# A two-layer graph network on one core: `chosen` laid out edge by edge, and the weighting of rows moved ahead of the next one-hots

## Chip, cores, metric

The kernel runs on one core of a Trainium2 chip. The time is the device time of one execution in microseconds (us); several executions are made and the median is given. The program has 166440 instructions.

## The reference

A graph with 18750 nodes of 64 features and 318750 edges (`src`, `dst`), sorted by one end. The features are normalized and clipped at zero, two layers of a denoising graph convolution follow, and input and layer outputs are added up. One layer, cut to what matters:

```python
f1 = x[row]; f2 = x[col]
h1 = relu(f1 @ nbW + nbb); h2 = relu(f2 @ selfW + selfb)
log_alpha = concatenate([h1, h2], axis=1) @ attW + attb
gate = sigmoid(log(u) - log1p(-u) + log_alpha)        # u: the edge's noise
mask = clip(gate * (ZETA - GAMMA) + GAMMA, 0.0, 1.0)[:, 0]
rowsum = segment_sum(mask, row) + EPS_DEG
d_inv_sqrt = clip(rowsum ** (-0.5), 0.0, 10.0)
vals = mask * d_inv_sqrt[row] * d_inv_sqrt[col]
out = segment_sum(vals[:, None] * f2, row)
# around both layers
h = maximum(layernorm(x), 0); result = x + h + layer1 + layer2
```

`log_alpha` is a sum of one number of the edge's row node and one of its column node, so the kernel computes two scores per node and gathers them per edge.

## The kernel before

The edges are first sorted into steps of 2048 (128 partitions x 16 columns, `CT` = 16), so that a step's columns each need only a window of 24 of the 147 groups of nodes (`HW` = 24). There are T = 156 steps, handled in TP = 78 pairs; a pair is one pass of the stage that this change touches. After sorting, each layer has these stages: scores of the nodes; **masks** (the stage of the change); the nodes' scaled features; messages of the edges; sums of the messages by node. There is a second, general path for graphs that don't fit the windows; this input doesn't take it.

The masks stage runs on five engines with semaphores between them and an order written out by hand on each. For pair p (buffer v = p % 2):

- SP (`load_local`) loads the index rows of each step, spread over all partitions (L435 `rlo_d`, L437 `crel_d`), and a window of column scores (L439).
- VectorE, `hots`: three one-hot comparisons, L1116 twice and L1118 once. ScalarE makes the fourth, `odd_hot`, in two instructions (L743, L745).
- TensorE, `gather_local` (L1516, L1521): the one-hots times the scores. It leaves in PSUM, for each of the pair's 32 edges of a partition, 24 candidates for the row score and 3 parts of the column score. It goes with one pair's lead: `gather_local(p + 1)`, then `add_rows(p - 1)`.
- VectorE, `h_hots` (L1121): a bf16 one-hot `h_hot`, stored n (0 to 23) outside, edge j innermost, that says which of the 24 candidates is meant.
- VectorE, `choose`: L1127 multiplies the 24 candidates in PSUM with `h_hot` and writes `chosen`, 28 x 32 numbers in f32. ScalarE (`gates`) puts the 3 parts (L752) and the noise term (L753) into the remaining 4 places. L1132 sums the 28 numbers of each edge into `gate`.
- ScalarE: sigmoid L757 and scaling L759. GpSimd (`split_masks`): six instructions, L558 to L565, which clip the mask, keep it, and split it into three bf16 parts (`mask_split`).
- VectorE, `weigh_rows` (L1145, twice): `h_hot` times the three parts. VectorE, `lo_hots` (L1138, twice): a one-hot of the row within its group.
- TensorE, `add_rows` (L1531): the products of the two, added up in PSUM to the row sums.

VectorE's order in pass p is `hots(p+2)`, `weigh_rows(p-1)`, `choose(p)`, `lo_hots(p)`, `h_hots(p+1)`. `weigh_rows(p-1)` waits for `mask_split` of pair p-1; `hots` waits for the loads and for TensorE to have read the buffer; `lo_hots` and `weigh_rows` wait for row sums two pairs back. In the last two passes of a layer there is no `hots`. ScalarE's order is: parts and noise of pair p, `odd_hot(p+2)`, sigmoid and scaling of pair p.

Of the kernel before, what the change touches and what calls it, by code (L numbers as in the profile page):

```python
# [30 lines left out]
CT = 2 * CH  # L31
T = NS // 2
ST = CT * P
# [16 lines left out]
HW = 24  # L50
# [8 lines left out]
def build(nc, x, src, dst, noise, params, out):  # L59
    f32, bf16, i32, u16, i16 = mybir.dt.float32, mybir.dt.bfloat16, mybir.dt.int32, mybir.dt.uint16, mybir.dt.int16  # L60
    ALU, ACT, AX = mybir.AluOpType, mybir.ActivationFunctionType, mybir.AxisListType
# [19 lines left out]
    with ctx:  # L81
# [3 lines left out]
        def sem(name):  # L85
            return ctx.enter_context(nc.semaphore(name))
# [33 lines left out]
        psG = ctx.enter_context(nc.psum_tensor("psG", [P, 6, 512], f32))  # L120
# [18 lines left out]
        def edges_f32(slot):  # L139
            return edge[:, slot * NC:(slot + 2) * NC].bitcast(f32)  # L140

        hif, rowf, ga, logit, gb, chif, coli = (edges_f32(s) for s in (0, 2, 4, 6, 9, 11, 13))
# [51 lines left out]

        far = edge[:, 9 * NC:15 * NC]
        col_hot = far[:, 0:4 * ST].rearrange("p (v u e) -> p v u e", v=2, u=2)
        chosen = far[:, 4 * ST:4 * ST + 4 * 2 * CT * (HW + 4)].bitcast(f32).rearrange("p (v n e) -> p v n e", v=2, n=HW + 4)
        crel_bc = flat_merge.bitcast(u16).rearrange("p (u e) -> p u e", u=2)
        q_bc = bcast[:, :, :].rearrange("p a e -> p (a e)").rearrange("p (u e) -> p u e", u=2)
        h_hot = scratch[:, 0:2 * HW * CT].bitcast(bf16).rearrange("p (v u n j) -> p v u n j", v=2, u=2, j=CT)  # L200
# [4 lines left out]
        gate = scratch[:, 2084:2084 + 4 * CT].rearrange("p (v e) -> p v e", v=2)  # L205
# [55 lines left out]
        selected = [sem("selected_r"), sem("selected_c")]  # L261
# [4 lines left out]
        dist_ready, logits_ready, sigmoid_ready, general_step = (sem(n) for n in ("dist_ready", "logits_ready", "sigmoid_ready", "general_step"))  # L266
        odd_hot_ready, extras_ready, gate_ready, parts_step, weighted_ready, row_sums_kept, mask_split = (sem(n) for n in ("odd_hot_ready", "extras_ready", "gate_ready", "parts_step", "weighted_ready", "row_sums_kept", "mask_split"))
# [34 lines left out]
        def wait(eng, semaphore, value):  # L302

            if not isinstance(value, int) or value > 0:
                eng.wait_ge(semaphore, value)  # L305
# [314 lines left out]
        def _(act):  # L620
# [70 lines left out]
            for L in range(2):  # L691
# [48 lines left out]
                def odd_hot(p_, v):  # L740
                    act.wait_ge(crel_loaded[1], (L * TP + p_ + 1) * 16)
                    wait(act, gathered[0], L * T + p_ * 2 - 2)
                    act.activation(col_hot[:, v, 1, :], crel_bc[:, 1, :], ACT.Abs, bias=npid[:, 0:1]).then_inc(dist_ready, 1)  # L743
                    act.wait_ge(dist_ready, L * TP + p_ + 1)
                    act.activation(col_hot[:, v, 1, :], col_hot[:, v, 1, :], ACT.Relu, bias=1.0, scale=-1.0).then_inc(odd_hot_ready, 1)  # L745

                def gates(i):
                    for v in range(2):
                        p_ = i * 2 + v
                        act.wait_ge(gathered[0], L * T + p_ * 2 + 2)  # L750
                        wait(act, logits_ready, L * TP + p_ - 1)
                        act.activation(chosen[:, v, HW:HW + 3, :], psG[:, 4 + v, 0:6 * CT].rearrange("p (e m) -> p m e", m=3), ACT.Copy)  # L752
                        act.activation(chosen[:, v, HW + 3, :], logit[:, bass.ds(p_ * 2 * CT, 2 * CT)], ACT.Copy).then_inc(extras_ready, 1)  # L753
                        if not isinstance(i, int) or p_ + 2 < TP:
                            odd_hot(p_ + 2, v)
                        act.wait_ge(logits_ready, L * TP + p_ + 1)
                        act.activation(gate[:, v, :], gate[:, v, :], ACT.Sigmoid, bias=attb[L][:, 0:1]).then_inc(gate_ready, 1)  # L757
                        act.wait_ge(gate_ready, (L * TP + p_) * 2 + 1)
                        act.activation(gate[:, v, :], gate[:, v, :], ACT.Relu, bias=eps[:, 2:3], scale=ZETA - GAMMA).then_inc(gate_ready, 1)  # L759
# [89 lines left out]
        def _(dve):  # L849
# [34 lines left out]
            n = 0  # L884
# [189 lines left out]
            for L in range(2):  # L1074
# [37 lines left out]
                def hots(p_, v):  # L1112
                    for u in range(2):
                        dve.wait_ge(lo_loaded[u], (L * TP + p_ + 1) * 16)
                        wait(dve, gathered[0], L * T + p_ * 2 + u - 3)
                        dve.tensor_scalar(q_hot[L][:, v, u, :], q_bc[:, u, :], pid[:, 0:1], None, ALU.is_equal).then_inc(one_hot_ready[0], 1)  # L1116
                    dve.wait_ge(crel_loaded[0], (L * TP + p_ + 1) * 16)
                    dve.tensor_scalar(col_hot[:, v, 0, :], crel_bc[:, 0, :], pid[:, 0:1], None, ALU.is_equal).then_inc(one_hot_ready[1], 1)  # L1118

                def h_hots(p_, v):  # L1120
                    dve.tensor_tensor(h_hot[:, v, :, :, :], hwin[:, :, :].unsqueeze(1).to_broadcast([P, 2, HW, CT]),  # L1121
                                      hb[:, bass.ds(p_ * 2 * CT, 2 * CT)].rearrange("p (u j) -> p u j", u=2).unsqueeze(2).to_broadcast([P, 2, HW, CT]), ALU.is_equal).then_inc(hi_one_hot_ready, 1)

                def choose(p_, v):
                    dve.wait_ge(gathered[0], L * T + p_ * 2 + 2)
                    dve.wait_ge(hi_one_hot_ready, L * TP + p_ + 1)
                    dve.tensor_tensor(chosen[:, v, 0:HW, :].rearrange("p n (u j) -> p u n j", u=2), psG[:, 2 * v:2 * v + 2, 0:CT * HW].rearrange("p u (j n) -> p u n j", n=HW),  # L1127
                                      h_hot[:, v, :, :, :], ALU.mult).then_inc(selected[0], 1)
                    dve.wait_ge(selected[0], L * TP + p_ + 1)
                    dve.wait_ge(extras_ready, L * TP + p_ + 1)  # L1130
                    wait(dve, mask_ready, L * TP + p_ - 1)
                    dve.tensor_reduce(gate[:, v, :], chosen[:, v, :, :].rearrange("p n e -> p e n"), AX.X, ALU.add).then_inc(logits_ready, 1)  # L1132

                def lo_hots(p_, v):
                    for u in range(2):
                        t = p_ * 2 + u
                        wait(dve, sums_added, L * T + t - 3)
                        dve.tensor_tensor(lo_hot[L][:, v, u, :, :], iota16[:, :, :],  # L1138
                                          lof[:, bass.ds(t * CT, CT)].unsqueeze(1).to_broadcast([P, P, CT]), ALU.is_equal).then_inc(lo_one_hot_ready, 1)

                def weigh_rows(p_, v):
                    dve.wait_ge(mask_split, L * TP + p_ + 1)
                    for u in range(2):
                        wait(dve, sums_added, L * T + p_ * 2 + u - 3)
                        dve.tensor_tensor(weighted[v][:, u, :, :, :], h_hot[:, v, u, :, :].unsqueeze(1).to_broadcast([P, 3, HW, CT]),  # L1145
                                          mask_parts[:, :, v, u * CT:(u + 1) * CT].unsqueeze(2).to_broadcast([P, 3, HW, CT]), ALU.mult).then_inc(weighted_ready, 1)

                def local_masks(i):
                    for v in range(2):
                        p_ = i * 2 + v  # L1150
                        if not isinstance(i, int) or p_ + 2 < TP:
                            hots(p_ + 2, v)
                        if not isinstance(i, int) or p_ > 0:
                            weigh_rows(p_ - 1, 1 - v)
                        choose(p_, v)
                        lo_hots(p_, v)
                        if not isinstance(i, int) or p_ + 1 < TP:
                            h_hots(p_ + 1, 1 - v)
# [26 lines left out]
                with dve.If(is_local):  # L1185
                    for v in range(2):
                        hots(v, v)
                    h_hots(0, 0)
                    local_masks(0)
                    steps(dve, 1, T // 4, local_masks)  # L1190
                    weigh_rows(TP - 1, 1)
                    dve.wait_ge(row_sums_ready, L + 1)
                    dve.tensor_reduce(abr[:, 0, :], psR[:, 1, 0:3 * HI].rearrange("p (m h) -> p h m", m=3), AX.X, ALU.add).then_inc(row_sums_kept, 1)
# [444 lines left out]
```

## Time and profile before

| | |
|---|---|
| median of 3 runs | 6487.39 us (6475.78 to 6487.63) |
| the profiled execution's own time | 6487.39 us |
| its span, first to last instruction | 6485.4 us |
| busy: VectorE, TensorE, ScalarE, GpSimd | 5289.4, 4466.8, 2494.6, 1248.2 us |
| the masks stage, first layer | from about 1850 to 2563 us |
| the masks stage, second layer | from about 4254 to 4970 us |

Engines are named PE (TensorE matmul), PEld (TensorE weight load), DVE (VectorE), ACT (ScalarE), POOL (GpSimd) and SP. L12 is line 12 of the kernel. Busy time leaves waiting out. VectorE starts an instruction slightly before the one ahead of it has ended, so times from start to start are what adds up to a period.

### The profile page before, as it was taken

Reading aid. Unit: us, or ns where it says so; the run is one execution under the profiler, and the core shown is the slowest. Engines: PE = TensorE matmul, PEld = TensorE weight load, DVE = VectorE, ACT = ScalarE, POOL = GpSimd, SP = SyncE. Lnnn points to the kernel's source line nnn. Section 1 sums busy time; section 2 is a strip of 40 time slices with the busy share of each in tenths; the row PEclk is TensorE's granted clock in tenths of the full one; section 3 lists DMA queues with packets and bytes.
Section 4 is the critical chain, followed back from the end, with each engine's and each line's share of the span. In section 5 each row is a group of like instructions: output and inputs, shape, how many; then the busy total and the mean of one; then the engine's idle time right before and its main releaser. Section 6 shows DMA issues by size and latency. Waiting matters only on the chain. (4 is left out here: it accounts for less than half of the span.)

```text
span 6485.4 us, 166440 instructions
## 1 busy us (share of the span) xinstructions
PE 4466.8 (69%) x58388; PEld 4025.2 (62%) x58388; DVE 5289.4 (82%) x10519; ACT 2494.6 (38%) x5126; POOL 1248.2 (19%) x1562
## 2 busy tenths in 40 slices
PE   3777777775878887355557677978885455557776
PEld 2666666664568886344547666578885344456666
DVE  8999999996469998999966666079998999966666
ACT  2566666662345553355510000445553455510000
POOL 0000000000013332000034544023332000034544
PEclk6777777775555555677678888555555677778888
DMA  2000000000356665799978987066765899979988
GB/s 67 0 0 0 0 0 0 0 0 13 8 205 230 231 232 171 268 331 332 332 238 243 249 244 213 0 215 229 231 230 163 281 332 332 332 233 247 250 247 227
DMA packets 438062, 1160.68 MB, mean 179 GB/s; under 512 B 211242, under 2 KB 216975, under 8 KB 437403
## 3 DMA queue, kind: packets, MB, share of 16 engines
q1 hardware_dynamic: 316671, 549.99, 27.2%
q0 software_dynamic: 75264, 354.33, 20.1%
q10 hardware_dynamic: 46036, 255.30, 10.4%
q8 instruction: 40, 0.66, 0.0%
q14 instruction: 51, 0.41, 0.0%
HBM read 936.26 MB, written 281.94 MB: 188 GB/s over the span
## 5 line engine op out<-in xcount | busy, mean ns | idle before, releaser
L1585 PE MATMUL psG<-y_window,area 128*128 128x64 bf16 x14976 | 678.6, 218 | 770.3 <-DVE area L1233 601.9
L1585 PEld LDWEIGHTS psG<-y_window,area 128*128 128x128 bf16 x14976 | 634.7, 115 | 814.4 <-issue 502.7
L1598 PE MATMUL psG<-work,edge 112*128 112x192 bf16 x7104 | 798.4, 284 | 381.3 <-DVE edge L1268 380.7
L1598 PEld LDWEIGHTS psG<-work,edge 112*128 112x128 bf16 x7104 | 757.0, 151 | 424.0 <-DVE edge L1268 340.1
L580 POOL DMA_INDIRECT work<-msg_d,widx x444 | 545.2, 1228 | 2074.7 <-issue 1627.0
L636 ACT ACTIVATE work<-iota,work 128x149 bf16<-128x149 f32 x2496 | 789.1, 406 | 0.0
L1407 PE MATMUL psG<-area,work 128*128 128x112 bf16 x2496 | 550.8, 390 | 336.8 <-DVE area L965 336.8
L1407 PEld LDWEIGHTS psG<-area,work 128*128 128x128 bf16 x2496 | 357.4, 148 | 485.1 <-issue 341.0
L1400 PE MATMUL psG<-work,merge 128*128 128x148 bf16 x4992 | 545.3, 294 | 70.0 <-ACT work L636 70.0
L1400 PEld LDWEIGHTS psG<-work,merge 128*128 128x128 bf16 x4992 | 528.8, 132 | 92.5 <-issue 66.7
L1268 DVE TENSOR_TENSOR edge<-y_edge,ids 112x2048 bf16<-112x2048 int16 x444 | 524.8, 1223 | 23.1
L810 ACT ACTIVATE work<-merge 128x1024 bf16<-128x1024 f32 x312 | 329.8, 1057 | 549.1 <-DVE merge L1243 549.1
L743 ACT ACTIVATE edge<-merge,npid 128x2048 bf16<-128x2048 uint16 x156 | 312.4, 2003 | 478.5 <-DMA merge<-crel_d 464.8
L805 ACT ACTIVATE work<-merge 128x1024 bf16<-128x1024 f32 x312 | 329.8, 1057 | 198.5 <-issue 93.9
L951 DVE SCALAR_TENSOR_TENSOR work<-merge,work,psG 128x148 bf16<-128x148 f32 x1248 | 367.6, 366 | 38.6 <-ACT work L627 38.6
L951 DVE SCALAR_TENSOR_TENSOR area<-merge,work,psG 128x148 bf16<-128x148 f32 x1248 | 367.6, 366 | 25.1 <-DVE work L946 18.2
L1247 DVE TENSOR_TENSOR work<-merge,work 128x1024 bf16<-128x1024 f32 x312 | 382.4, 1226 | 2.2 <-ACT work L810 2.2
L1238 DVE TENSOR_TENSOR merge<-psG,edge 128x1024 f32<-128x1024 f32 x312 | 380.1, 1218 | 2.2 <-PE psG L1585 2.2
L1243 DVE TENSOR_TENSOR merge<-merge,work 128x1024 f32<-128x1024 f32 x312 | 380.3, 1219 | 1.0 <-ACT work L805 1.0
L1263 DVE TENSOR_TENSOR ids<-work,shift 112x32 int16<-112x32 int16 x222 | 47.4, 214 | 371.2 <-DMA work<-msg_d,widx 370.5
L1598 PE MATMUL psG<-area,merge 112*128 112x192 bf16 x2304 | 251.0, 278 | 106.9 <-DVE merge L1268 106.9
L558 POOL TENSOR_SCALAR area<-area 128x32 f32<-128x32 f32 x156 | 65.6, 420 | 1327.9 <-ACT area L759 1327.9
(254 smaller groups left out, 8341.7 us busy)
## 6 DMA issues: line engine op xcount, KB each, us to landing
msg_d<-work ACTq DMA_DIRECT2D x312, 784.0 KB, 4.6
area<-rlo_d SPq DMA_DIRECT2D x312, 512.0 KB, 4.2
merge<-crel_d SPq DMA_DIRECT2D x312, 512.0 KB, 5.0
area<-crelp_d SPq DMA_DIRECT2D x312, 512.0 KB, 5.7
y_window<-y_d SPq DMA_DIRECT2D x312, 48.0 KB, 3.7
work<-msg_d,widx POOLq DMA_INDIRECT x444, 10.2
y_d<-cur SPq DMA_DIRECT2D x7, 1008.0 KB, 3.8
y_d<-work SPq DMA_DIRECT2D x7, 1008.0 KB, 4.8
```

What stands on the lines that cost most here:

```text
L580: pool.indirect_dma_start(out=windows[par][0:WP, g, :, :].rearrange("p s w -> p (s w)"), out_offset=None, in_=msg_d, in_offset=bass.Indire ...
L636: ins = act.activation(below[:, h, k, :], iota_all[:, :], ACT.Sign, bias=keyf[:, bass.ds(t * CT + k, 1)], scale=-1.0)
L805: act.activation(staged[:, u, :, 0:D], scaled[:, u % 2, :, :], ACT.Copy).then_inc(first_part, 1)
L951: ins = dve.scalar_tensor_tensor(picks[h][:, k, :], iota_half, keyf[:, bass.ds(t * CT + k, 1)], psG[:, h, 0:HB], ALU.is_equal, ALU.mult, a ...
L1238: dve.tensor_tensor(scaled[:, h, :, :], psG[:, 2 * h:2 * h + 2, :].rearrange("p a (j d) -> p (a j) d", d=D), ga[:, bass.ds(t * CT, CT)].un ...
L1243: dve.tensor_tensor(scaled[:, u % 2, :, :], scaled[:, u % 2, :, :], staged[:, u, :, 0:D], ALU.subtract).then_inc(rest_ready, 1)
L1247: dve.tensor_tensor(staged[:, u, :, 2 * D:MW], scaled[:, u % 2, :, :], staged[:, u, :, D:2 * D], ALU.subtract).then_inc(third_part, 1)
L1268: dve.tensor_tensor(q_one_hots[s][0:WP, g, :, :], iota_rows[0:WP, :, :], ids[0:WP, s, g * WIN:(g + 1) * WIN].unsqueeze(1).to_broadcast([WP ...
L1400: ins = pe.matmul(psG[:, h, 0:HB], sides[:, s, :], below[:, h, k, s:s + HB], start=s == 0 and k == 0, stop=s == 1 and k == CT - 1)
L1407: ins = pe.matmul(psG[:, 2 + h, 0:RECS * CT], place[:, h, :, k], spread_rec[:, h, :, :, k], start=k == 0, stop=k == CT - 1)
L1585: ins = pe.matmul(psG[:, 2 * h + k // CH, k % CH * D:(k % CH + 1) * D], col_one_hots[:, h, k * P:(k + 1) * P], y_window[:, h, m * D:(m + 1 ...
L1598: ins = pe.matmul(psG[:, slot_, 0:MW], q_one_hots[slot_][0:WP, g, :, s], windows[slot_][0:WP, g, s, 0:MW], start=g == 0 and s == 0, stop=g ...
```

## The change

Two things. `chosen` is stored with the edge outside and its 28 numbers innermost, where the 28 numbers were outside; all four instructions that touch it follow, and L1127 goes through its operands in the new order, `h_hot` keeping its layout. And `weigh_rows(p-1)` is issued ahead of `hots(p+2)` on VectorE.

```diff
-        chosen = far[:, 4 * ST:4 * ST + 4 * 2 * CT * (HW + 4)].bitcast(f32).rearrange("p (v n e) -> p v n e", v=2, n=HW + 4)
+        chosen = far[:, 4 * ST:4 * ST + 4 * 2 * CT * (HW + 4)].bitcast(f32).rearrange("p (v e n) -> p v e n", v=2, n=HW + 4)
...
-                        act.activation(chosen[:, v, HW:HW + 3, :], psG[:, 4 + v, 0:6 * CT].rearrange("p (e m) -> p m e", m=3), ACT.Copy)
-                        act.activation(chosen[:, v, HW + 3, :], logit[:, bass.ds(p_ * 2 * CT, 2 * CT)], ACT.Copy).then_inc(extras_ready, 1)
+                        act.activation(chosen[:, v, :, HW:HW + 3], psG[:, 4 + v, 0:6 * CT].rearrange("p (e m) -> p e m", m=3), ACT.Copy)
+                        act.activation(chosen[:, v, :, HW + 3:HW + 4], logit[:, bass.ds(p_ * 2 * CT, 2 * CT)].unsqueeze(2), ACT.Copy).then_inc(extras_ready, 1)
...
-                    dve.tensor_tensor(chosen[:, v, 0:HW, :].rearrange("p n (u j) -> p u n j", u=2), psG[:, 2 * v:2 * v + 2, 0:CT * HW].rearrange("p u (j n) -> p u n j", n=HW),
-                                      h_hot[:, v, :, :, :], ALU.mult).then_inc(selected[0], 1)
+                    dve.tensor_tensor(chosen[:, v, :, 0:HW].rearrange("p (u j) n -> p u j n", u=2), psG[:, 2 * v:2 * v + 2, 0:CT * HW].rearrange("p u (j n) -> p u j n", n=HW),
+                                      h_hot[:, v, :, :, :].rearrange("p u n j -> p u j n"), ALU.mult).then_inc(selected[0], 1)
...
-                    dve.tensor_reduce(gate[:, v, :], chosen[:, v, :, :].rearrange("p n e -> p e n"), AX.X, ALU.add).then_inc(logits_ready, 1)
+                    dve.tensor_reduce(gate[:, v, :], chosen[:, v, :, :], AX.X, ALU.add).then_inc(logits_ready, 1)
...
                 def local_masks(i):
                     for v in range(2):
                         p_ = i * 2 + v
+                        if not isinstance(i, int) or p_ > 0:
+                            weigh_rows(p_ - 1, 1 - v)
                         if not isinstance(i, int) or p_ + 2 < TP:
                             hots(p_ + 2, v)
-                        if not isinstance(i, int) or p_ > 0:
-                            weigh_rows(p_ - 1, 1 - v)
                         choose(p_, v)
```

## Rows read from the trace of the kernel before

**Rows 1.** The page: busy us, share of the span, instructions.

```profile
PE 4466.8 (69%) x58388; PEld 4025.2 (62%) x58388; DVE 5289.4 (82%) x10519; ACT 2494.6 (38%) x5126; POOL 1248.2 (19%) x1562
```

**Rows 2.** Windows view, masks stage: busy PE, PEld, DVE, ACT, POOL; clock; DMA.

```profile
1900.00:2500.00 600.00, 529.09 (x10569) 525.01 (x10568) 585.25 (x661) 322.77 (x397) 219.93 (x396) 0.50 0.69 231
```

**Rows 3.** Source view of L1127, first layer: ns min/median/max, first and last start.

```profile
L1127 DVE TENSOR_TENSOR edge<-psG,area x78: 949/951/953, 1851.1 to 2551.6; 128x768 f32<-128x768 f32 x78
```

**Rows 4.** Waits view, 2000 to 2400 us: total us, times, longest.

```profile
PE psR L1531 <- DVE edge L1145: 24.6, 22, 1.2
```

**Rows 5.** Timeline of one pass: start us, us, engine, line, tiles, count.

```profile
2100.76 0.33 SPq L437 DMA_DIRECT2D merge<-crel_d  x1
...
2107.89 0.95 DVE L1127 TENSOR_TENSOR edge<-psG,area 128x768 f32<-128x768 f32 x1
2108.87 1.80 DVE L1132 TENSOR_REDUCE area<-edge 128x32 f32<-128x896 f32 x1
2109.70 0.33 SPq L437 DMA_DIRECT2D merge<-crel_d  x1
2110.59 2.36 DVE L1138 TENSOR_TENSOR cur<-iota,edge 128x2048 bf16<-128x2048 bf16 x2
2110.70 0.32 ACT L757 ACTIVATE area<-area,attb 128x32 f32<-128x32 f32 x1 [1.02 <-DVE area L1132]
...
2111.29 0.23 ACT L752 ACTIVATE edge<-psG 128x96 f32<-128x96 f32 x1
...
2111.54 0.41 POOL L558 TENSOR_SCALAR area<-area 128x32 f32<-128x32 f32 x1 [5.15 <-ACT area L759]
...
2112.87 0.56 DVE L1121 TENSOR_TENSOR area<-hwin,edge 128x768 bf16<-128x768 bf16 x1
...
2113.35 1.40 DVE L1116 TENSOR_SCALAR cur<-area,pid 128x2048 bf16<-128x2048 uint16 x2
...
2114.68 0.74 DVE L1118 TENSOR_SCALAR edge<-merge,pid 128x2048 bf16<-128x2048 uint16 x1
...
2114.97 0.55 POOL L565 TENSOR_TENSOR area<-area 128x32 bf16<-128x32 f32 x1
...
2115.55 1.43 DVE L1145 TENSOR_TENSOR area<-area 128x1152 bf16<-128x1152 bf16 x2
...
2116.89 0.95 DVE L1127 TENSOR_TENSOR edge<-psG,area 128x768 f32<-128x768 f32 x1
```

**Rows 6.** Timeline of the first layer's last-but-one pass (in brackets idle time, releaser).

```profile
2544.47 1.79 DVE L1132 TENSOR_REDUCE area<-edge 128x32 f32<-128x896 f32 x1
...
2549.24 0.24 POOL L563 TENSOR_TENSOR area<-area 128x32 f32<-128x32 f32 x1 [0.15 <-POOL area L562]
...
2549.97 0.24 POOL L565 TENSOR_TENSOR area<-area 128x32 bf16<-128x32 f32 x1
2550.24 1.43 DVE L1145 TENSOR_TENSOR area<-area 128x1152 bf16<-128x1152 bf16 x2 [1.22 <-POOL area L565]
```

**Rows 7.** Groups by line and form, whole kernel: count, busy us, mean ns, idle.

```profile
L1132 DVE TENSOR_REDUCE area<-edge 128x32 f32<-128x896 f32 x156 | 281.7, 1806 | 8.5
L1263 DVE TENSOR_TENSOR ids<-work,shift 112x32 int16<-112x32 int16 x222 | 47.4, 214 | 371.2 <-DMA work<-msg_d,widx 370.5 <-issue 0.4
L890 DVE COPY edge<-psG 128x416 f32<-128x416 f32 x18 | 18.8, 1251 | 0.0
L1061 DVE TENSOR_REDUCE st<-cur 128x21 f32<-128x1344 f32 x7 | 10.9, 1553 | 0.2
L1193 DVE TENSOR_REDUCE abr<-psR 128x147 f32<-128x441 f32 x2 | 1.2, 616 | 11.3 <-PE psR L1559 11.3
L1080 DVE CAST ab_parts<-ab 128x294 bf16<-128x294 f32 x2 | 0.6, 315 | 207.2 <-ACT ab L716 207.2
L663 ACT ACTIVATE merge<-psG 128x512 uint16<-128x512 f32 x4 | 9.8, 2444 | 0.0
L661 ACT ACTIVATE area<-psG 128x512 uint16<-128x512 f32 x8 | 5.8, 728 | 93.1 <-PE psG L1430 88.4 <-DMA row_d<-merge 4.7
```

## The prediction

> **What bounds the kernel now.** I began with the page's shares: VectorE (DVE) is busy 82% of the span, more than any other engine [rows 1]. A share over a whole program says little about one stage, so I next took the two stretches in which the changed code runs, one in each layer. There VectorE is busy 585 of 600 us and TensorE 529 of 600 [rows 2]. The stage makes 78 passes over pairs of steps in each layer; the product at L1127 runs once a pass, and its first and last starts in the first layer give (2551.6 - 1851.1) / 77 = 9.10 us a pass [rows 3]. TensorE works 0.88 x 9.10 = 8.0 us of it and stands idle the rest, waiting for VectorE's L1145: 24.6 us in 400, and as much again for the other buffer [rows 4]. So VectorE's own queue sets the period, and what matters is what stands in that queue, in order.
>
> One pass, start to start [rows 5]: the two L1145 (`weigh_rows`) 1.34 us, product L1127 0.98, sum L1132 1.72 to the next start (1.80 to its end), two L1138 (`lo_hots`) 2.28, L1121 (`h_hots`) 0.48, two L1116 and L1118 (`hots`) 2.0, and about 0.2 until L1145 starts again. Those 0.2 us are the clue. L1145 needs the split masks, and they come out of a chain that begins where L1132 ends (2110.67): ScalarE L757 at 2110.70, L759, then six GpSimd instructions from L558 at 2111.54 to L565, which ends at 2115.52, and L1145 starts at 2115.55. That chain takes 4.88 us, and VectorE fills it with 4.76 us of `lo_hots`, `h_hots` and `hots`. The reader is to see that it is covered almost exactly.
>
> **The change, part by part.**
>
> (a) The order. `weigh_rows(p-1)` moves ahead of `hots(p+2)`. It takes the three `hots` instructions (2.0 us) out of the cover: between the end of L1132 and L1145 only `lo_hots` and `h_hots` are left. L1145 can't start until L565 of the same pair is done, and behind it in VectorE's queue stand `hots`, `choose` and so the next L1132, which feeds the next chain. It is a closed loop: L1132 ends, chain, L1145, `hots`, L1127, L1132. What the chain lasts once `hots` has left it can be read, because the last two passes of each layer's loop have no `hots` (p+2 is beyond the end). There L1132 ends at 2544.47 + 1.79 = 2546.26, GpSimd's L563 takes 0.24 instead of the usual 0.55, and L1145 starts at 2550.24 after 1.22 us of idle time [rows 6]. The chain: 3.98 us, against 4.88 with `hots` over it. (It is shorter because GpSimd's instructions last 0.24 us with VectorE idle and 0.55 beside `hots`.) With `hots` now outside, a pass costs 3.98 + 2.0 where it cost 4.92 (9.10 less 1.34, 0.98 and 1.80 is 4.98; the chain of the timeline gives 4.88; I take 4.92): **+1.06 us**. Bounds: if the chain kept its 4.88, +1.96; if nothing at all held GpSimd up, some 2.9 (L558 begins 0.87 after L1132's end, then five steps of 0.36, L563 to L565 being two of them in rows 6, and a last 0.24), -0.01. I take 3.98, since the last passes are the very sequence that the change makes.
>
> The Trainium skill (SBUF — State Buffer, "SBUF: two separate sides") says that VectorE in a two-port mode or with two SBUF inputs and GpSimd take a shared port pair as an exclusive lock, one blocking the other for a whole instruction. The rows at 0.24 and 0.55 us agree with it; by that rule alone too the chain would shorten once VectorE idles, and 3.98 would stay.
>
> (b) The sum, L1132. It now reads `chosen` with consecutive elements next to each other instead of 128 bytes apart. Today it takes 1806 ns for 896 elements. Reductions that run at one rate are L1061 (1344 elements from SBUF, contiguous, 1553 ns) and L1193 (441 from PSUM, 616 ns); the line through them has a slope of 1.038 ns an element and gives 158 + 930 = 1088 ns for 896 [rows 7]. **-0.72 us**. Bounds: nothing gained, if the stride isn't what costs; -0.72 is also the most, as both rows are already at the rate of all f32 instructions here.
>
> (c) The product, L1127. It now writes `chosen` with n innermost, reads PSUM contiguously, and reads `h_hot` (bf16) with n innermost, which lies 16 elements, 32 bytes, apart. Today it is 951 ns [rows 3]: 158 + 768 x 1.038 = 955, so its PSUM operand, read 96 bytes apart now, costs nothing for that and has nothing to give back. What a read at 32 bytes costs no row shows. On either side: L1080 reads f32 8 bytes apart and takes 315 ns for 294 elements, no dearer than any; L1132 reads 128 bytes apart and pays (1806 - 1088) / 896 = 0.80 ns an element; L1263 reads int16 392 bytes apart and pays (214 - 158 - 33) / 32 = 0.7; the dearest stride on this engine is L890, a PSUM copy that writes 96 bytes apart: (1251 - 158 - 432) / 416 = 1.6 [rows 7]. So 0 to 1.6 x 768, or 0 to +1.2 us. The two reads at 128 and 392 bytes cost much the same, so the price looks like a step that lies somewhere between 8 and 128 bytes. On which side of it 32 is, one far row suggests: ScalarE's L663 writes 16-bit elements 16 bytes apart and takes 2444 ns, L661 writes as many contiguously in 728. That is another engine, and a write, so I take from it only that 16 bytes can be too far. I take the read's own price, 0.80 x 768 = **+0.61**.
>
> The Trainium skill (Advanced Engine Details and Errata, "Memory Cachelines") puts it as 16-byte lines in SBUF, with a penalty when every access falls in another one. The free 8-byte row and the dear 128-byte row agree; by that rule `h_hot` at 32 bytes pays in full and (c) takes back most of (b), and without it (c) would be nothing.
>
> (d) ScalarE's L752 and L753 now write 112 bytes apart: at worst 1.6 ns for each of 128 elements, 0.2 us. They run right behind L759, at 2111.3, and L1132 needs them at about 2117.9, so 6 us of cover hide them. Uncovered they would be worth 156 x 0.2 = 31 us.
>
> (e) What waits for `hots`. TensorE wants a pair's one-hots a full pass later, and is itself idle 1 us a pass. The loads (SP L435, L437) are released by `hots` and now go out some 2 us later against L1145, but the pass is longer too. ScalarE's odd one-hot is a loop of its own: a `crel` load issued at 2100.76 and the next at 2109.70, 8.94 us [rows 5]. It fits in 9.10 barely and in 10.1 easily; SP adds nothing to it until its later release reaches ScalarE, which has about 0.3 us left if the pass is 9.4 and over 1 if it is 10. L1145 earlier lets TensorE start L1531 earlier, which nobody waits for: `lo_hots` asks for sums two pairs back.
>
> **Sum.** A pass: +1.06 - 0.72 + 0.61 = +0.95, so 10.05 us. (a) applies where both halves exist, p = 1 to 75 in each of two layers, 150 passes; the other 6 get -0.11 each. 150 x 0.95 - 0.7 = +142 us. The profiled execution's own time is 6487.39, about its span of 6485.4, and equals the median of the three runs, so no correction: **6629 us**. About 0.2% (13 us) is what a measurement of this kernel can tell from no change; that is 0.09 us a pass.
>
> **Rivals.**
> - *The 32-byte read is free.* Then a pass is +0.34 and the total 150 x 0.34 - 6 x 0.72 = +47: 6534. For it: the stride is a quarter of L1132's, and no row of this engine has it. 17%.
> - *Layout doesn't matter at all*, L1132 costs 1.8 us because of its 32 outputs: L1132 and L1127 stay as they are, +1.06 a pass, +159: 6646. Against it: L1193 has 147 outputs and is at full rate. 4%.
> - *The chain keeps its 4.88 us.* With (b) and (c) as forecast, +1.85 a pass, +277: 6764. Against it stands rows 6. 4%.
> - *No change.* Free read and a chain of 3.64 us: 3.98 less 0.34. The very last pass, with nothing of VectorE over GpSimd's second half, would have to be the rule. 4%.
> - *Faster.* One mechanism: GpSimd's chain gets out from under VectorE. If it falls below 3.55 us with the free read, a pass drops under 9.01; at 2.9 VectorE would want 8.4, and the loop of ScalarE's loads would hold it at 8.94: -0.16 x 150 = -24, so 6463. For it: TensorE's idle time goes, and VectorE's work shrinks by 0.72. Against: both `lo_hots` still run over the start of the chain, as they do in rows 6. 5%.
>
> **Numbers.** The forecast has 66%; its own range, with the read at 0.5 to 1.1 ns an element and the chain at 3.8 to 4.3, is 6570 to 6710. To hold 8 in 10 the range has to take in the free read with its own spread, and leaves out the kept chain, no change and faster: 6515 to 6695. Faster by over 0.2%: 5%. Within: 4%. Slower: 91%.
>
> **What would show it.** In the profile after: L1145 idle before it about 1.2 us each time, released by GpSimd's L565, some 180 us in total; L563 and L565 at 0.24 us; L1132 at 1.09; L1127 at about 1.57; the product's starts 10.05 us apart; TensorE's waits for L1145 longer, its busy time the same. All else outside the two stages unmoved. The prediction is wrong if L1127 stays at 0.95 (then 6534), if L563 and L565 keep 0.55 us, or if ScalarE's sigmoid (L757) no longer starts when L1132 ends but behind its own one-hots; then the loads' loop is the bound, and the pass is longer than I say.

## The result, and the profile after

The changed kernel takes 6641.65 us (median of 4 runs, 6623.27 to 6645.11), the kernel before 6486.65 beside it. The ratio is 1.0238 with a 95% interval of 1.0216 to 1.0260: slower by 155 us, against a forecast of +142 us and 6629 us. The profiled execution's span is 6639.7 us, 154.3 above that of before.

The page of the kernel after; the busy shares answer to [rows 1]:

```profile
span 6639.7 us, 166476 instructions
...
PE 4464.0 (67%) x58388; PEld 4020.8 (61%) x58388; DVE 5275.7 (79%) x10519; ACT 2499.6 (38%) x5126; POOL 1104.2 (17%) x1562
```

VectorE does 14 us less work than before in a kernel that is 154 us longer. So the time went into waiting. The windows view puts it into one place; here it is for the stretch of [rows 2], and for the messages, sums and scores between the two masks stages (us, busy time of PE, PEld, DVE, ACT, POOL, granted clock, DMA):

```profile
1900.00:2500.00 600.00, 473.61 (x9475) 469.87 (x9472) 520.25 (x595) 289.17 (x355) 144.19 (x359) 0.50 0.63 208
...
2648.00:4340.00 1692.00, 1049.72 (x12989) 925.71 (x12989) 1185.29 (x1414) 435.61 (x670) 363.56 (x294) 0.73 0.79 241
```

VectorE was busy 585 of these 600 us before, and is busy 520 now. TensorE falls from 529 to 474, at the same granted clock of 0.50 (1.2 GHz). The two masks stages, from the first L1127 to the last pair of L1145, are 76.8 and 75.8 us longer; together that is 152.6 of the 154.3. The stretch between them is 8.5 us longer with the same work in it (VectorE busy 1185 us, and 1184 before), the one after them 6.8 us shorter; together they leave 1.7 us. The change doesn't touch them: the stretch between is 1696.4 us before, 1704.9 here, and 1709.7 in the run below in which only the order is changed. What moves them wasn't followed up.

Inside a stage, the same views as in [rows 3], [rows 7] and [rows 4] (source view of L1127, groups by form, waits from 2000 to 2400 us), of the kernel after:

```profile
L1127 DVE TENSOR_TENSOR edge<-psG,area x78: 1512/1592/1619, 1851.2 to 2628.4; 128x768 f32<-128x768 f32 x78
```

```profile
L1127 DVE TENSOR_TENSOR edge<-psG,area 128x768 f32<-128x768 f32 x156 | 248.4, 1592 | 0.0
...
L1132 DVE TENSOR_REDUCE area<-edge 128x32 f32<-128x896 f32 x156 | 169.5, 1086 | 8.5
...
L1145 DVE TENSOR_TENSOR area<-area 128x1152 bf16<-128x1152 bf16 x156 | 111.3, 755 | 101.3 <-POOL area L565 101.3
L1145 DVE TENSOR_TENSOR edge<-area 128x1152 bf16<-128x1152 bf16 x156 | 111.3, 755 | 105.3 <-POOL area L565 105.3
```

L1145 in the kernel before:

```profile
L1145 DVE TENSOR_TENSOR area<-area 128x1152 bf16<-128x1152 bf16 x156 | 111.4, 756 | 14.5 <-POOL area L565 4.9
L1145 DVE TENSOR_TENSOR edge<-area 128x1152 bf16<-128x1152 bf16 x156 | 111.3, 755 | 23.0 <-POOL area L565 22.7
```

And the waits, after again:

```profile
PE psR L1531 <- DVE edge L1145: 42.8, 20, 2.3
PE psR L1531 <- DVE area L1145: 41.3, 20, 2.1
DVE edge L1145 <- POOL area L565: 27.1, 20, 1.5
...
DVE area L1145 <- POOL area L565: 24.5, 20, 1.2
```

A pass is (2628.4 - 1851.2) / 77 = 10.09 us, against 9.10. The product grew from 951 to 1592 ns, 100 us over 156 passes (its group is 248.4 us busy, 156 x 951 ns was 148.4); the sum fell from 1806 to 1086 ns, 112 us less (281.7 to 169.5); and VectorE stands idle 206.6 us in total before L1145, all of it for GpSimd's L565. Before the change it was 37.5 us, 27.6 of them for L565. 100 - 112 + 169 = 157 us. Against the 154 us of the span the 3 us that are too many are idle time that L1116 has lost (43.5 us before, 40.3 now). One pass in the timeline, to be laid beside [rows 5]:

```profile
2099.20 1.09 DVE L1132 TENSOR_REDUCE area<-edge 128x32 f32<-128x896 f32 x1
...
2100.20 2.36 DVE L1138 TENSOR_TENSOR cur<-iota,edge 128x2048 bf16<-128x2048 bf16 x2
...
2102.49 0.56 DVE L1121 TENSOR_TENSOR area<-hwin,edge 128x768 bf16<-128x768 bf16 x1
...
2103.26 0.24 POOL L563 TENSOR_TENSOR area<-area 128x32 f32<-128x32 f32 x1 [0.15 <-POOL area L562]
...
2104.27 1.43 DVE L1145 TENSOR_TENSOR area<-area 128x1152 bf16<-128x1152 bf16 x2 [1.23 <-POOL area L565]
...
2105.62 1.41 DVE L1116 TENSOR_SCALAR cur<-area,pid 128x2048 bf16<-128x2048 uint16 x2
...
2106.94 0.75 DVE L1118 TENSOR_SCALAR edge<-merge,pid 128x2048 bf16<-128x2048 uint16 x1
...
2107.61 1.58 DVE L1127 TENSOR_TENSOR edge<-psG,area 128x768 f32<-128x768 f32 x1
...
2109.22 1.09 DVE L1132 TENSOR_REDUCE area<-edge 128x32 f32<-128x896 f32 x1
```

From L1132's end (2100.29) to L1145 (2104.27) are 3.98 us, as in the last-but-one pass of [rows 6], with the same 0.24 us for L563 and about 1.2 us of nothing on VectorE.

### The profile page after: what moved, and what is told of

It is laid out like the page before. It is cut to its first block and busy times, and to the rows that moved or that the text cites. A ratio compares the mean times of both kernels' runs of the same rounds, so it can differ in the third digit from the quotient of the medians.

```text
span 6639.7 us, 166476 instructions
## 1 busy us (share of the span) xinstructions
PE 4464.0 (67%) x58388; PEld 4020.8 (61%) x58388; DVE 5275.7 (79%) x10519; ACT 2499.6 (38%) x5126; POOL 1104.2 (17%) x1562
## 5 line engine op out<-in xcount | busy, mean ns | idle before, releaser
L743 ACT ACTIVATE edge<-merge,npid 128x2048 bf16<-128x2048 uint16 x156 | 313.3, 2009 | 708.1 <-DMA merge<-crel_d 708.1
```

## The experiments

**The two parts alone.** First the order alone:

```diff
                 def local_masks(i):
...
+                            weigh_rows(p_ - 1, 1 - v)
                         if not isinstance(i, int) or p_ + 2 < TP:
                             hots(p_ + 2, v)
-                        if not isinstance(i, int) or p_ > 0:
-                            weigh_rows(p_ - 1, 1 - v)
```

> Only the order is changed: weigh_rows ahead of hots, chosen stored as before. If the loop through GpSimd's chain sets the pass, L1132's end, chain, L1145, hots, L1127, L1132, a pass is 9.10 + 1.06 = 10.16 us and the kernel takes 6487 + 150 x 1.06 = 6646 us, the same as the full change within 10 us, with L1145 idle about 1.2 us before each pass. If the loss comes mainly from the dearer product (L1127 at 1.6 us), this kernel stays within 30 us of the one before.

Measured: 6644.13 us, ratio 1.0245 (1.0221 to 1.0269), and the same waits as in the full change (26.9 and 24.4 us in 400 where that has 27.1 and 24.5). The pass is (2629.1 - 1851.6) / 77 = 10.10 us:

```profile
L1127 DVE TENSOR_TENSOR edge<-psG,area x78: 944/950/954, 1851.6 to 2629.1; 128x768 f32<-128x768 f32 x78
```

The order alone is the whole loss.

The layout alone, which is the rest of the diff:

> Only the layout of chosen is changed, VectorE's order is as before. The sum saves 0.72 us a pass, the product costs 0.64 more (1592 less 951 ns), so VectorE's work shrinks by 0.08 us a pass: 6487 - 156 x 0.08 = 6475 us, on the edge of what can be told from no change. If the 32-byte read stood in some other engine's way too, it would be slower; if the product's price hid behind something, up to 156 x 0.72 = 112 us faster.

Measured: 6462.97 us, ratio 0.9976 (0.9964 to 0.9989). The profiled span is 6474.6, 10.8 below that of before, and the pass 9.03 us against 9.10, as worked out:

```profile
L1127 DVE TENSOR_TENSOR edge<-psG,area x78: 1514/1611/1630, 1851.2 to 2546.7; 128x768 f32<-128x768 f32 x78
```

The median over 12 runs is 21 us lower, its interval 7 to 23. So the layout by itself is a small gain, from a sum that is cheaper by 0.72 and a product that is dearer by 0.66. In the full change it is smaller still: with the order changed, a pass is 10.10 us with the old layout and 10.09 with the new. The old sum takes only 1.77 us there, so that the new one saves 0.69, which the product's 0.64 nearly uses up.

**What the 32-byte read costs in place.**

```diff
-                                      h_hot[:, v, :, :, :].rearrange("p u n j -> p u j n"), ALU.mult).then_inc(selected[0], 1)
+                                      h_hot[:, v, :, :, :].rearrange("p u n j -> p u (n j)").rearrange("p u (j n) -> p u j n", n=HW), ALU.mult).then_inc(selected[0], 1)
```

> The changed kernel, but L1127 reads h_hot in the order in which it lies in memory, so that the wrong candidates are picked (the masks are not the reference's; the amount of work is the same). If the 32-byte read is the whole price of L1127, it goes back to 951 ns and a pass to 10.09 - 0.64 = 9.45 us, the kernel to 6642 - 96 = 6546 us, still slower than before. If the price is in writing chosen in rows of 24 of 28, L1127 stays at 1.59 us and the time at 6642.

Measured: 6549.54 us, ratio 1.0103 (1.0082 to 1.0125). The product is back at 949 ns, so the read is its whole price, and the writing in rows of 24 of 28 costs nothing. The order still makes the kernel slower. But the pass is (2590.8 - 1851.2) / 77 = 9.61 us, not 9.45. The waits view of this kernel, 2000 to 2400 us, shows why:

```profile
DVE edge L1145 <- POOL area L565: 32.2, 21, 2.0
...
DVE area L1145 <- POOL area L565: 29.3, 21, 1.9
ACT area L757 <- DVE area L1132: 0.7, 2, 0.4
```

ScalarE's sigmoid L757 hardly ever waits for L1132 here (in 2 of 42 passes; in the full change in 33 of 40): it starts when L745, the odd one-hot, lets it, on average 0.55 us after L1132 has ended. One pass of this kernel's timeline:

```profile
2211.10 1.09 DVE L1132 TENSOR_REDUCE area<-edge 128x32 f32<-128x896 f32 x1
2211.35 1.91 ACT L745 ACTIVATE edge<-edge 128x2048 bf16<-128x2048 bf16 x1
...
2213.17 0.31 ACT L757 ACTIVATE area<-area,attb 128x32 f32<-128x32 f32 x1
2213.29 0.33 SPq L437 DMA_DIRECT2D merge<-crel_d  x1
...
2218.47 2.01 ACT L743 ACTIVATE edge<-merge,npid 128x2048 bf16<-128x2048 uint16 x1 [4.16 <-DMA merge<-crel_d]
```

L1132 ends at 2212.19 and L745 at 2213.26; SP issues the next odd load at 2213.29. The load goes out 0.02 to 0.03 us behind L745 in 37 of the 41 passes from 2000 to 2400 us. From there to L743, which waits for its data, are 5.60 us on average (5.11 in the kernel before), and L743 and L745 take 3.96: 9.6 us, the pass. So ScalarE's loop of load and odd one-hot, (e) in the prediction, is on the path here, with a load that lands later.

Through the load this loop hangs on the moved `hots`. From 1900 to 2500 us, L743 starts on average 8.27 us after L1118, the last of `hots`, has ended, and 8.31 us in the kernel before, although the load is issued 2.64 us after L1118's end here and 3.22 there. `hots`, load, odd one-hot, sigmoid, chain, L1145, `hots` is then a second loop, over two passes: 8.27 us to L743, 3.96 for the odd one-hot, 3.66 from L757 to L1145 and 3.42 from there to L1118's end, 19.3 in all or 9.7 a pass. The two are about equally long. No run releases the load earlier in this kernel, so how much of the 0.16 us is due to them isn't shown.

**The price of a distance, by itself.** The probes run while VectorE waits for the scores; `J` is the distance in bf16 elements, `e` in f32 elements.

```diff
+            for rep in range(3):
+                for J in (1, 2, 4, 8, 16, 32, 64):
+                    j = min(J, 16)
+                    n = 384 // j
+                    link(dve.tensor_tensor(probe_out.rearrange("p (u j n) -> p u j n", u=2, j=j), psR[:, 0:2, 0:384].rearrange("p u (j n) -> p u j n", n=n),
+                                           probe_bf[:, 0:2 * n * J].rearrange("p (u n j) -> p u n j", u=2, j=J)[:, :, 0:j, :], ALU.mult))
+                for e in (1, 2, 4, 8, 16, 32):
+                    link(dve.tensor_reduce(probe_out[:, 0:32].rearrange("p (a e) -> p a e", e=e), probe_f32.rearrange("p (a n e) -> p a e n", n=28, e=e), AX.X, ALU.add))
```

> The changed kernel with 39 extra VectorE instructions ahead of the first layer, while VectorE waits for the scores: three times a product of 768 elements from PSUM with bf16 elements that lie 2, 4, 8, 16, 32, 64 and 128 bytes apart, and a sum of 896 f32 elements that lie 4, 8, 16, 32, 64 and 128 bytes apart. If the price is a step, the product is 0.95 us up to some distance below 32 bytes and 1.59 us from there on, and the sum 1.09 and 1.80 us, with the step at the same number of bytes for both. If it grows with distance, 64 and 128 bytes cost the product more than 1.59 us.

The timeline of the first repetition, products then sums. The rows in order are distances of 2 and 8 bytes (4 bytes is the same), 16, 32, 64 and 128 for the product, and 4, 8, 16, 32, 64 and 128 for the sum:

```profile
1800.45 0.96 DVE L1083 TENSOR_TENSOR edge<-psR,edge 128x768 f32<-128x768 f32 x1
...
1802.43 0.96 DVE L1083 TENSOR_TENSOR edge<-psR,edge 128x768 f32<-128x768 f32 x1
1803.42 1.51 DVE L1083 TENSOR_TENSOR edge<-psR,edge 128x768 f32<-128x768 f32 x1
1804.97 1.56 DVE L1083 TENSOR_TENSOR edge<-psR,edge 128x768 f32<-128x768 f32 x1
1806.56 1.44 DVE L1083 TENSOR_TENSOR edge<-psR,edge 128x768 f32<-128x768 f32 x1
1808.03 1.44 DVE L1083 TENSOR_TENSOR edge<-psR,edge 128x768 f32<-128x768 f32 x1
1809.51 1.09 DVE L1086 TENSOR_REDUCE edge<-edge 128x32 f32<-128x896 f32 x1
1810.63 1.09 DVE L1086 TENSOR_REDUCE edge<-edge 128x32 f32<-128x896 f32 x1
1811.75 1.75 DVE L1086 TENSOR_REDUCE edge<-edge 128x32 f32<-128x896 f32 x1
1813.54 1.75 DVE L1086 TENSOR_REDUCE edge<-edge 128x32 f32<-128x896 f32 x1
1815.32 1.65 DVE L1086 TENSOR_REDUCE edge<-edge 128x32 f32<-128x896 f32 x1
1817.00 1.66 DVE L1086 TENSOR_REDUCE edge<-edge 128x32 f32<-128x896 f32 x1
```

It is a step, between 8 and 16 bytes, at the same place for 2-byte and 4-byte elements, and beyond it distance doesn't add. The other two repetitions agree within 0.04 us; in the last, with nothing else running, the product at 32 bytes takes 1.52 us. The kernel as a whole took 6658.94 us in its one run. The Trainium skill (Advanced Engine Details and Errata, "Memory Cachelines") has lines of 16 bytes and says that two hits on a line are needed for full rate; elements 8 bytes apart, which are free here, make just two.

**The chain as the bound.** Of GpSimd's six instructions the second, a copy of the mask, isn't needed by the split. It is moved behind it, in the changed kernel and in the one before:

```diff
+                        mask_now = masks_now[v]
+                        wait(pool, mask_ready, L * TP + p_ - 1)
...
-                        pool.tensor_copy(ga[:, cols], mask_now[:, :]).then_inc(mask_ready, 1)
...
                         pool.tensor_tensor(mask_parts[:, 2, v, :], mask_rest, mask_parts[:, 1, v, :], ALU.subtract).then_inc(mask_split, 1)
+                        pool.tensor_copy(ga[:, cols], mask_now[:, :]).then_inc(mask_ready, 1)
```

> The changed kernel, but GpSimd makes its copy of the mask (0.85 us, the second of its six instructions, which the split doesn't need) after the split instead of ahead of it; the clipped mask has two buffers for that. If the chain from L1132's end to L1145 sets the pass, it shortens from 3.98 us to about 3.6 (the next instruction in line still waits for VectorE's second L1138), the pass from 10.09 to about 9.7, and the kernel takes 6642 - 150 x 0.37 = about 6587 us. If something else holds L1145 up (TensorE's sums, a load), nothing changes.

Measured: 6583.05 us, ratio 1.0166 (1.0140 to 1.0193), a pass of 9.76 us. An edit on an engine that is busy 17% of the span took 0.33 us off the pass and some 59 us off the time: the chain sets the pass.

> The same edit of GpSimd in the kernel before. There the chain is covered except for 0.1 to 0.25 us a pass. Theory: L1145 no longer waits, VectorE's own work of 8.80 us would be the pass, but the loop of ScalarE's odd one-hot and its load holds it at 8.94: 6485 - 156 x 0.16 = 6460 us. Rival: GpSimd's copy now runs beside L1145 and L1127 and delays VectorE, so that nothing or less is gained.

Measured: 6433.6 us, ratio 0.9930 (0.9904 to 0.9955), so 29 to 62 us faster. The pass is (2534.0 - 1852.0) / 77 = 8.86 us. VectorE is busy 595.72 of the 600 us from 1900 on: its own work is the bound. I had expected 6460, from a floor of 8.94 us read off the loads; that floor isn't there, the 6440 or so of VectorE's own 8.80 us is what it comes to, and GpSimd's copy delays nobody.

To this kernel a second edit is added: SP may issue the odd `crel` load when L743 has read the buffer, and not only when L745 has ended.

```diff
-                        wait(sp, (one_hot_ready[1], odd_hot_ready)[u], L * TP + i * 2 + s // 2)
+                        wait(sp, (one_hot_ready[1], dist_ready)[u], L * TP + i * 2 + s // 2)
```

> The kernel before with the same edit of GpSimd, and the load of crel for the odd step released when L743 has read it instead of when L745 has ended, which takes 1.92 us out of the loop of 8.94. If that loop is the next bound, the pass goes to VectorE's 8.80 us: 6485 - 156 x 0.30 = 6438 us, about 22 us below the kernel with the edit of GpSimd alone. If it isn't, the two are equal.

Measured: 6445.34 us, ratio 0.9941 (0.9919 to 0.9963), a pass of 8.86 us, no different from the run without it. The loop of loads bounds nothing there.

**A kernel that beats both.** Both edits, the new layout, VectorE's order of before, and a second `h_hot`:

```diff
+        h_flip = sb("h_flip", [P, 2, 2, CT, HW], bf16)
...
+                def flip(p_, v):
+                    act.wait_ge(hi_one_hot_ready, L * TP + p_ + 1)
+                    wait(act, selected[0], L * TP + p_ - 1)
+                    act.activation(h_flip[:, v, :, :, :], h_hot[:, v, :, :, :].rearrange("p u n j -> p u j n"), ACT.Copy).then_inc(flipped, 1)
...
-                    dve.wait_ge(hi_one_hot_ready, L * TP + p_ + 1)
+                    dve.wait_ge(flipped, L * TP + p_ + 1)
...
-                                      h_hot[:, v, :, :, :].rearrange("p u n j -> p u j n"), ALU.mult).then_inc(selected[0], 1)
+                                      h_flip[:, v, :, :, :], ALU.mult).then_inc(selected[0], 1)
```

> Both of those edits, VectorE's order as before, chosen in the new layout, and h_hot copied by ScalarE into a second buffer with n innermost, so that L1127 reads in a row and L1145 still reads its own layout. VectorE: 951 ns for L1127 and 1086 for L1132, 8.80 - 0.72 = 8.08 us a pass. TensorE's two parts last 3.7 and 4.6 us, 8.3 together, and become the bound: 6485 - 156 x 0.8 = 6360 us, faster than both kernels. If ScalarE's extra copy (about 0.9 us, behind L1121) delays the sigmoid or L1127, the pass stays above 8.5 and the time above 6390.

Measured: 6378.54 us, ratio 0.9838 (0.9817 to 0.9859): 1.6% faster than the kernel before, 263 us below the changed one. The pass is 8.46 us and not the 8.3 expected. Groups of this kernel, 2000 to 2400 us (its L1138 is the product, L1143 the sum, L755 ScalarE's copy):

```profile
L755 ACT ACTIVATE h_flip<-area 128x768 bf16<-128x768 bf16 x47 | 77.4, 1646 | 89.4 <-DVE area L1132 89.4
...
L1143 DVE TENSOR_REDUCE area<-edge 128x32 f32<-128x896 f32 x48 | 52.1, 1086 | 1.6
...
L1138 DVE TENSOR_TENSOR edge<-psG,h_flip 128x768 f32<-128x768 f32 x48 | 45.5, 947 | 0.0
```

Product and sum are both at their contiguous price, while ScalarE pays 1.65 us for the distant read, not 0.9. TensorE is busy 567 of 600 us and VectorE 575, so with this order of work there is little left to gain. Which wait holds the pass at 8.46 wasn't settled.

Then each of the two edits taken back:

> The fastest kernel so far (chosen in the new layout, h_hot copied by ScalarE, GpSimd's copy last), but the odd crel load is again released by L745's end. If the loop of load (4.6 to 5.0 us to landing) and the two odd instructions (3.93 us) is a bound once VectorE and TensorE allow 8.46 us a pass, the pass becomes 8.6 to 8.9 us and the kernel takes 6379 + 156 x 0.3 = about 6425 us (6400 to 6450). If that loop bounds nothing, as it didn't at 8.86 us a pass, the time stays at 6379.

Measured: 6398.98 us, ratio 0.9866 (0.9848 to 0.9884), a pass of 8.63 us. ScalarE now waits for the odd load at 42 of about 47 passes, 44.9 us in 400, against 13 and 7.7 with the early release. The pass lies where the loop of load and odd one-hot puts it (4.65 us on average from the load's issue to L743, and 3.96); in the medians it is 20 us, at the lower edge of what was expected, and the two intervals just overlap.

> The fastest kernel so far, but GpSimd makes its copy of the mask second again, which lengthens the chain to about 4.9 us. VectorE's loop of chain, L1145, L1127 and L1132 is then 4.9 + 1.34 + 0.98 + 1.09 = 8.3 us, just below the 8.46 measured; with ScalarE's later sigmoid (0.1 to 0.3 us) it is 8.4 to 8.6. Between no change (6379) and 6410 us. If the copy costs its full 0.7 us a pass, 6379 + 109 = 6488.

Measured: 6389.86 us, ratio 0.9857 (0.9832 to 0.9881), a pass of 8.54 us. The copy is covered for the most part; the interval doesn't separate it from the kernel without.

## Why the prediction was right, and where it was off

**(a) The order**, +1.06 us a pass: right. The order alone made the pass 10.10 us, 1.00 more, and the kernel ratio is the same as for the full change. The chain is 3.98 us in the pass shown, 4.05 on average over the first layer's (3.98 to 4.28), and shortening it alone brought the time down, which shows it as the bound. That this could be sized came from the last passes of the kernel before, which already ran in the new order.

**(b) The sum**, -0.72 us: right, 1086 ns against 1088.

**(c) The product**, +0.61 us: 0.64 measured in the full change, and with the read in a row 0. The step between 8 and 16 bytes is what the two far rows and ScalarE's row had only suggested.

**(d)** L752 and L753 went from about 0.24 and 0.22 to 0.24 and 0.25 us: nothing.

**(e) The loads' loop: wrong as put.** I took the 8.94 us between two odd loads for the loop's own length. It is what the loop did when nothing asked for more: with the copy moved, passes of 8.86 us went by with the same release. In the kernel with `h_flip` and the late release the pass was 8.63, so the floor is no higher than that. In all three the next load goes out as soon as L745 has ended; what gives is the time until L743 starts on its data, 5.11, 4.88 and 4.65 us on average from 2000 to 2400 us. The step did not enter the forecast, but the rival "faster" was priced with it. What I had said of the later loads, 0.3 us left at a pass of 9.4, was nearer: in the kernel with the read in a row this slack was used up, by a load that landed later rather than by SP, and the pass came out at 9.61, 0.16 above the sum.

**The sum:** +0.95 a pass expected, +0.99 measured between the first and last starts, and +1.01 in the regular passes of the first layer (without the first and last three, 9.09 and 10.10 us). The span grew by 154.3 us where I had forecast 142, and 150 x 0.06 = 9 of these 12 us lie in the regular passes. Half of the 0.06 is the product. The other half is the order: the chain lasts 4.05 us on average where I had put 3.98, and 4.96 before where I had put 4.92. The remainder is 1.6 us in the first layer's first pass (13.33 us, 11.70 before), which I had left out, and the 1.7 us outside the two stages. The idle time at L1145, 206.6 us where I had said about 180, is 1.32 us a wait and not 1.2. TensorE's busy time is unchanged and its waits for L1145 nearly doubled in 400 us (24.6 to 42.8 on one buffer), as said.

The rivals: the free read is refuted by the probes, the layout that doesn't matter by the 1086 ns, the kept chain by the 3.98 us. Two further ones, no change and faster, needed the free read and a chain of 3.64 us or less; even with GpSimd's copy out of the chain, in the same order, the pass was 9.76.

## What to carry to other kernels

When an engine's queue covers a chain through other engines (here sum, sigmoid, six small GpSimd instructions, weighting), count what stands in that queue between the chain's first and last instruction before moving anything: work that is taken out of the cover has to be paid for, less what the chain itself gains. Here 2.0 us came out, the chain became 0.9 us shorter, and a pass grew by about 1.0. Look for the passes at the ends of the loop, in which part of the work is missing; they often run the very order that is proposed. And a transposed view moves a price rather than removing it: see which other operand is then read at a distance, and whether an engine with time to spare can turn it over once. Last, a loop that closes without a gap in the profile need not be a floor: where a load is part of it, look at what the load does in a kernel that asks for more.

## What the runs showed of the hardware that was not expected

- VectorE reads at full rate up to 8 bytes between elements, and pays 0.6 to 0.8 ns an element from 16 bytes on, with 2-byte and 4-byte elements alike. At 64 and 128 bytes it is slightly cheaper than at 16 and 32 (1.44 against 1.51 to 1.56 us for 768 elements, 1.65 against 1.75 for 896).
- Such a read is dearer in the busy stage than alone: the product at 32 bytes takes 1.52 us with nothing else running and 1.59 to 1.61 in the stage, the sum at 128 bytes 1.65 by itself, 1.77 in the stage with only the order changed and 1.81 before. Contiguous reads take the same in both, 0.95 or 0.96 and 1.09 us. What it collides with wasn't tried.
- ScalarE pays too: 1646 ns for a copy of 768 bf16 elements read 32 bytes apart. From L661's 728 ns for 512 elements and L745's 1915 for 2048, both in a row, one in a row would be about 930; that is an estimate.
- The odd load landed no sooner for being issued sooner after the loads that `hots` releases. In six kernels (before, after, each part alone, the read in a row, the changed kernel with GpSimd's copy last) L743 started on its data 8.22 to 8.35 us after L1118's end, although SP issued it 2.33 us after that end in one and 3.32 us in another (averages from 1900 to 2500 us). What the load waits for wasn't tried.
